# Two-layer graph network on one core: who issues the adjacency stores, and how the edges' fields and keys are laid out in memory

**Profile.** One profiled execution on the slowest core, in us unless ns is written; L12 is line 12 of the kernel. 1 busy time (PEld: TensorE's weight loads), 2 busy tenths in 40 slices (PEclk: granted clock), 3 DMA queues, 4 the chain that ended last, 5 costly groups with the idle time before them and its releaser, 6 DMA issues.

```text
span 7682.0 us, 96654 instructions
## 1 busy us (share of the span) xinstructions
PE 4338.9 (56%) x19868; PEld 3743.1 (49%) x19869; DVE 3895.8 (51%) x8771; ACT 417.4 (5%) x1409; POOL 4129.5 (54%) x4109
## 2 busy tenths in 40 slices
PE   4544534516677777755555544555554555554799
PEld 1433434415566666744444433444443444443699
DVE  7554545677745555435555534555543555553411
ACT  0111101110000000000000000000000000000100
POOL 2566657611066666656666666666665666666000
PEclk9555555558955555555555555555555555555899
DMA  2333454405522222222222212222222222222376
GB/s 64 108 115 111 124 127 125 124 23 154 159 62 63 63 63 63 58 54 64 63 64 64 65 50 65 64 65 64 64 61 55 63 65 64 64 64 51 149 270 238
DMA packets 540070, 671.65 MB, mean 87 GB/s; under 512 B 102862, under 2 KB 425131, under 8 KB 529996
## 3 DMA queue, kind: packets, MB, share of 16 engines
q0 software_dynamic: 143584, 320.73, 15.8%
q1 hardware_dynamic: 393026, 345.94, 14.6%
q10 hardware_dynamic: 3418, 4.48, 0.2%
HBM read 511.17 MB, written 160.80 MB: 87 GB/s over the span
## 4 chain that ended last, share of the span: by engine, by line
another core or an unknown queue 28%; DVE 24%; PE 19%; issue 18%; DVEq 4%; DMA 3%; POOL 2%; SPq 1%; ACT 1%; ACTq 0%; POOLq 0%; PEldq 0%; PEld 0%
PE ps L1101 6%; DVE gap L1180 5%; DVE U L1205 4%; PE ps L876 4%; DVE U L1145 3%; PE ps L888 3%; DVE gap L1164 2%; PE ps L989 2%; DMA U<-edge_fe 2%; POOL U L680 2%; DVEq L1164 1%; DVE gap L1168 1%; DVEq L1180 1%; DVE gap L1160 1%
## 5 line engine op out<-in xcount | busy, mean ns | idle before, releaser
L680 POOL DMA_INDIRECT U<-tab_f,stage x3224 | 3197.0, 992 | 2100.9 <-issue 950.5
L888 PE MATMUL ps<-U 128*125 128x128 f32 x8160 | 2130.8, 418 | 458.7 <-DVE U L1205 233.3
L888 PEld LDWEIGHTS ps<-U 128*125 128x125 f32 x8160 | 1731.2, 300 | 667.7 <-issue 667.2
L876 PE MATMUL ps<-gap 128*128 128x125 f32 x2816 | 842.8, 453 | 1742.1 <-DVE gap L1168 1010.8
L876 PEld LDWEIGHTS ps<-gap 128*128 128x128 f32 x2816 | 657.5, 324 | 1927.7 <-DVE gap L1168 1097.6
L1180 DVE SCALAR_TENSOR_TENSOR gap<-gap,U,ps 128x125 f32<-128x125 f32 x1408 | 487.8, 346 | 1856.3 <-remote 1572.1
L680 POOL DMA_INDIRECT U<-tab_he,stage x806 | 839.5, 1042 | 597.9 <-ACT stage L746 283.0
L1145 DVE TENSOR_TENSOR U<-dloc,iota_p 128x500 f32<-128x500 f32 x1225 | 835.1, 682 | 577.7 <-DMA U<-tab_f,stage 517.6
L989 PE MATMUL ps<-U 125*128 x1632 | 421.6, 440 | 669.2 <-ACT U L783 409.9
L989 PEld LDWEIGHTS ps<-U 125*128 125x128 f32 x1632 | 362.6, 327 | 728.8 <-issue 728.8
L1205 DVE TENSOR_TENSOR U<-U,ex_it 128x512 f32<-128x512 f32 x1020 | 705.9, 692 | 0.0
(11 more groups left out here) (241 smaller groups left out, 2463.4 us busy)
## 6 DMA issues: line engine op xcount, KB each, us to landing
adj<-gap SPq DMA_DIRECT2D x1408, 64.0 KB
edge_fe<-U SPq DMA_DIRECT2D x204, 256.0 KB
U<-edge_fe SPq DMA_DIRECT2D x204, 256.0 KB, 3.0
U<-tab_f,stage POOLq DMA_INDIRECT x3224
ex_it<-adj SPq DMA_DIRECT2D x30, 1600.0 KB, 6.2
U<-adj SPq DMA_DIRECT2D x30, 1600.0 KB, 6.2
fe_a<-adj SPq DMA_DIRECT2D x15, 1600.0 KB, 6.2
U<-tab_he,stage POOLq DMA_INDIRECT x806
```

The source lines that it names most:

```text
L680: pool.indirect_dma_start(to[:, k, j, :], None, table, bass.IndirectOffsetOnAxis(ap=stage[:, k, j:j + 1], axis=0)).then_inc(got[k], 16)
L876: mm = nc.tensor.matmul(ps[:, 7 * BANK + j * CELL:7 * BANK + (j + 1) * CELL], hot_p[:, k % 2, j, :], prod[:, k % 2, j, :], start=True, sto ...
L888: mm = nc.tensor.matmul(ps[0:BN, bass.ds(b * F, F)], hot[:, k, j, :], ga[:, k, j, :], start=False, stop=False, skip_group_check=True)
```

**Starting point.**

- time, median of 3 runs: 7711.03 us (7701.76 to 7712.64)
- the profiled execution's own time: 7684.18 us
- its span: 7682.0 us
- PE busy, share of the span: 4338.9 us, 56%
- GpSimd (POOL) busy: 4129.5 us, 54%
- VectorE (DVE) busy: 3895.8 us, 51%
- ScalarE (ACT) busy: 417.4 us, 5%
- TensorE's granted clock, mean of the span: 0.566
- chain that ended last: another core or an unknown queue / DVE / PE / issue: 28% / 24% / 19% / 18%
- indirect gathers of the message passes (line 680, from `tab_f`): x3224, 992 ns each
- adjacency stores (SyncE): x1408, 64.0 KB each
- field gathers for the window items (line 691): x33, 553.5 to 594.3 us
- key loads (lines 550 and 553): x32, 1086.4 to 1145.7 us

**Reference program.**

```python
fh = (h @ W_head.T); ft = (h @ W_tail.T); fe = (h @ W_ent.T)     # each as (n, 8, 16)
e = einsum('ehd,xhd->eh', leaky_relu(fh[src] * ft[dst], 0.2), attn) * log(deg)[dst] / 16
ex = exp(e - segment_max(e, dst)[dst]); a = ex / segment_sum(ex, dst)[dst]
f = fe
for _ in range(5):
    f = 0.85 * segment_sum(f[src] * a[:, :, None], dst) + 0.15 * fe
rst = f + h
x = x + relu(layer_norm(rst) @ W_ff1.T + b_ff1) @ W_ff2.T + b_ff2 + rst
# second layer, with self loops added and h = relu(layernorm(x))
norm = dinv[src] * w * dinv[dst]
for W, b in layers:                       # 3, relu between them
    h = segment_sum((h @ W)[src] * norm[:, None], dst) + b
x = x + h
```

**Patch.** The three sorted fields (`src`, `dst`, `edge_weight`) lie in one table with a row of 3 x 128 words for each tile of 128 edges, so one indirect DMA fetches all three fields of an item; this takes the place of three. The keys are stored in chunk order by eight DMAs, and a chunk is then loaded as one contiguous stretch for its eight partitions. The adjacency stores move from SyncE to ScalarE: each pass first stages four groups, and in the loop ScalarE stages group i + 4, loads both target addresses with one instruction sequence that has no bounds assertion, waits for the running sum of group i and issues its two stores.

```diff
         tab_f = dram("tab_f", (N_NODES, F))
-        srt = {n: dram("sorted_" + n, (TILES, P), d)
-               for n, d in (("src", I32), ("dst", I32), ("edge_weight", F32))}
+        FIELDS = ("src", "dst", "edge_weight")
+        srt = dram("sorted", (TILES, len(FIELDS), P), I32)
+        plain = [dram("sorted_" + n, (TILES, P), I32) for n in FIELDS]
         packed = [dram(f"packed{k}", (TILES * P, 4)) for k in range(SORT_PASSES)]
         item_bucket_d = dram("item_bucket_d", (KB * P,), I32)
-        item_key_d = dram("item_key_d", (KB * P, P))
+        item_key_d = dram("item_key_d", (CHUNKS, KB * P // CHUNKS, P))
...
         dst_allw = hT[:, 2 * TILES:3 * TILES]
-        row_raw = [U[:, k * KB * P:(k + 1) * KB * P].rearrange("p (k e) -> p k e", e=P) for k in range(3)]
-        row_i = [row_raw[0].bitcast(I32), row_raw[1].bitcast(I32), row_raw[2]]
+        row_all = U[:, 0:3 * KB * P].bitcast(I32).rearrange("p (k n) -> p k n", k=KB)
+        row_i = [row_all[:, :, n * P:(n + 1) * P] for n in range(2)]
+        row_w = U[:, 0:3 * KB * P].rearrange("p (k n) -> p k n", k=KB)[:, :, 2 * P:3 * P]
         row_f = [ga_flat[:, TILES + k * KB * P:TILES + (k + 1) * KB * P].rearrange("p (k e) -> p k e", e=P) for k in range(3)]
...
-        win_rows = [U[:, k * WIN_ITEMS:(k + 1) * WIN_ITEMS] for k in range(3)] + [raw[:]]
+        win_all = U[:, 0:3 * WIN_ITEMS].rearrange("p (k n) -> p k n", k=KW)
+        win_src, win_dst, win_wt = (win_all[:, :, n * P:(n + 1) * P] for n in range(3))
+        win_bkt = U[:, 3 * WIN_ITEMS:4 * WIN_ITEMS].rearrange("p (k e) -> p k e", e=P)
+        win_rows = [win_src, win_bkt, win_dst, win_wt]
+        win_to = [win_src, win_bkt, win_dst, raw[:].rearrange("p (k e) -> p k e", e=P)]
         win_tmp = [U[:, 3 * WIN_ITEMS + k * WINDOWS:3 * WIN_ITEMS + (k + 1) * WINDOWS] for k in range(3)]
-        assert 3 * WIN_ITEMS + 3 * WINDOWS <= 2 * NB * F and 3 * F + 2 * D_FF <= WIN_ITEMS
+        assert 4 * WIN_ITEMS <= 2 * NB * F and 3 * WIN_ITEMS + 3 * WINDOWS <= 2 * NB * F and 3 * F + 2 * D_FF <= WIN_ITEMS
...
-            in_rows = {n: a[n][0:TILES * P].rearrange("(p t) -> p t", p=P) for n in srt}
+            in_rows = {n: a[n][0:TILES * P].rearrange("(p t) -> p t", p=P) for n in FIELDS}
             sp.dma_start(dst_all, in_rows["dst"]).then_inc(dst_in, 16)
             sp.dma_start(dst_next, a["dst"][1:TILES * P + 1].rearrange("(p t) -> p t", p=P)).then_inc(dst_in, 16)
-            for n in srt:
-                sp.dma_start(srt[n].rearrange("(a t) e -> a (t e)", a=2),
-                             a[n][0:TILES * P].rearrange("(a n) -> a n", a=2)).then_inc(edges_copied, 16)
+            for k, n in enumerate(FIELDS):
+                of = a[n] if n != "edge_weight" else a[n].bitcast(I32)
+                sp.dma_start(srt[:, k, :], of[0:TILES * P].rearrange("(t e) -> t e", e=P)).then_inc(edges_copied, 16)
             sp.dma_start(h0[0:BN], nodes_of(a["x"])).then_inc(x_in, 16)
...
             sp.wait_ge(rows_ready, 3)
-            sp.dma_start(item_key_d.rearrange("(k p) e -> p k e", p=P), row_f[1]).then_inc(key_out, 16)
+            steps = P // CHUNKS
+            for n in range(steps):
+                sp.dma_start(item_key_d.rearrange("c (k n) e -> n c k e", n=steps)[n],
+                             row_f[1][n * CHUNKS:(n + 1) * CHUNKS]).then_inc(key_out, 16)
...
                     sp.wait_ge(win_cols, 4)
-                    sp.dma_start(cols_d, U[:, 0:3 * WIN_ITEMS]).then_inc(win_out, 16)
+                    for n in range(3):
+                        sp.dma_start(cols_d[:, n * WIN_ITEMS:(n + 1) * WIN_ITEMS].rearrange("p (k e) -> p k e", e=P),
+                                     win_to[n]).then_inc(win_out, 16)
                 if r0 == KEY_LOAD_AT:
-                    sp.wait_ge(key_out, 16)
-                    sp.wait_ge(win_out, 32)
-                    chunks = item_key_d.rearrange("(r c) e -> c r e", c=CHUNKS)
+                    sp.wait_ge(key_out, 16 * steps)
+                    sp.wait_ge(win_out, 64)
                     for c in range(CHUNKS):
-                        sp.dma_start(key[c * HEADS:(c + 1) * HEADS, :].rearrange("p (r e) -> p r e", e=P),
-                                     chunks[c, 0:CI - 1].partition_broadcast(HEADS)).then_inc(key_in, 16)
-                    for c in range(CHUNKS):
+                        own = item_key_d[c].rearrange("r e -> (r e)")
+                        sp.dma_start(key[c * HEADS:(c + 1) * HEADS, :],
+                                     own[0:KEY_MAIN].partition_broadcast(HEADS)).then_inc(key_in, 16)
                         sp.dma_start(key_last[c * HEADS:(c + 1) * HEADS, :],
-                                     chunks[c, CI - 1].partition_broadcast(HEADS)).then_inc(key_in, 16)
+                                     own[KEY_MAIN:L].partition_broadcast(HEADS)).then_inc(key_in, 16)
                 with sp.Fori(r0, r1) as r:
...
             sp.wait_ge(targets_ready, 1)
-            for n in range(HOPS):
-                if n:
-
-                    with sp.Fori(0, BUILD_ITERS) as r:
-                        for k in range(SLOTS):
-                            sp.wait_ge(acc_ready, r * SLOTS + (steps_before(n) + k + 2))
-                            for j in range(BG):
-                                to = sp.value_load(target[0:1, bass.ds(win_item(n, r, k, j), 1)], min_val=0,
-                                                   max_val=WINDOWS + WIN_SPARE - 1)
-                                sp.dma_start(adj[:, bass.ds(to, 1), :].rearrange("p w c -> p (w c)"),
-                                             win_acc[:, k, j, :]).then_inc(acc_out[k], 16)
-                if n < HOPS - 1:
-                    for k in range(BANKS):
-                        b0, b1 = bank_buckets(k)
-                        sp.wait_ge(sums_out, n * BANKS + k + 1)
-                        sp.dma_start(nodes_of(tab_f)[:, b0:b1], na[0:BN, b0:b1]).then_inc(table_out, 16)
+            for n in range(HOPS - 1):
+                for k in range(BANKS):
+                    b0, b1 = bank_buckets(k)
+                    sp.wait_ge(sums_out, n * BANKS + k + 1)
+                    sp.dma_start(nodes_of(tab_f)[:, b0:b1], na[0:BN, b0:b1]).then_inc(table_out, 16)
...
             pool.wait_ge(tiles_known, 1)
+            tiles = srt.rearrange("t n e -> t (n e)")
             for k in range(KB):
-                for name, to in zip(("src", "dst", "edge_weight"), row_i):
-                    pool.indirect_dma_start(to[:, k, :], None, srt[name],
-                                            bass.IndirectOffsetOnAxis(ap=item_t[:, k:k + 1], axis=0)).then_inc(rows_in, 16)
+                pool.indirect_dma_start(row_all[:, k, :], None, tiles,
+                                        bass.IndirectOffsetOnAxis(ap=item_t[:, k:k + 1], axis=0)).then_inc(rows_in, 16)
...
             for k in range(KW):
-                for name, to in zip(("src", "dst", "edge_weight"), (win_rows[0], win_rows[2], win_rows[3])):
-                    to = to[:, k * P:(k + 1) * P]
-                    pool.indirect_dma_start(to if name == "edge_weight" else to.bitcast(I32), None, srt[name],
-                                            bass.IndirectOffsetOnAxis(ap=win_t[:, k:k + 1], axis=0)
-                                            ).then_inc(win_rows_in, 16)
+                pool.indirect_dma_start(win_all[:, k, :].bitcast(I32), None, tiles,
+                                        bass.IndirectOffsetOnAxis(ap=win_t[:, k:k + 1], axis=0)).then_inc(win_rows_in, 16)
             for r0, r1 in cut(WIN_GATHER_AT, FULL_ITERS, ITERS):
...
+            def store_windows(s, r, k):
+
+                _, to = nc.values_load_multi_w_load_instructions(
+                    target[0:1, bass.ds(win_item(s, r, k), BG)], engines=(act.engine,), min_val=0,
+                    max_val=WINDOWS + WIN_SPARE - 1, skip_runtime_bounds_check_because=WHY_WINDOWS)
+                act.wait_ge(acc_ready, r * SLOTS + (steps_before(s) + k + 2))
+                for j in range(BG):
+                    act.dma_start(adj[:, bass.ds(to[j], 1), :].rearrange("p w c -> p (w c)"),
+                                  win_acc[:, k, j, :]).then_inc(acc_out[k], 16)
+
             def stage_pass(s):
-                with act.Fori(0, ITERS) as r:
-                    for k in range(SLOTS):
-                        act.wait_ge(groups_done, r * SLOTS + (s * GROUPS + k + 1))
-                        stage_group(r, k)
+                for k in range(SLOTS):
+                    act.wait_ge(groups_done, s * GROUPS + k + 1)
+                    stage_group(0, k)
+                for r0, r1 in cut(0, BUILD_ITERS, ITERS - 1):
+                    with act.Fori(r0, r1) as r:
+                        for k in range(SLOTS):
+                            act.wait_ge(groups_done, r * SLOTS + (s * GROUPS + SLOTS + k + 1))
+                            stage_group(r, k, SLOTS)
+                            if r0 < BUILD_ITERS:
```

(28 more changed lines are left out.)

**Outcome.** Faster: a run takes 0.59% less time than it did.

| | before | after |
|---|---|---|
| time, median of 5 runs | 7704.43 us (7701.76 to 7712.64) | 7663.81 us (7644.12 to 7667.42) |
| the profiled execution's span | 7682.0 us | 7665.3 us |
| ratio after to before | | 0.9941, 95% interval 0.993 to 0.9952 |

The change takes 41 us off. I had forecast 7610 us, 101 us off the 7711.03 us of the first three runs (the median of five is 7704.43), with a range of 7330 to 7850 us. The direction was right, the size was less than half. All ratios here are taken over executions in the chip's usual state; a slower one occurred once, in one of four executions of the kernel with short clears in every pass (7986.59 us).

The account below looks back on a forecast made before the run. The prediction took the build passes to hold most of the span, limited by slow sequencers while GpSimd gathers without pause. It summed 7711 - 30 (build passes) - 28 (window gathers) - 40 (keys) = 7613 us, predicting 7610, range 7330 to 7850.

Parts of the forecast that it names:

- the two costs of the move: Build passes: dropped assertion and register load against the rest put on ScalarE; taken to cancel, 30 us off over 704 groups.
- The picture behind it: Build passes: sequencers run slowly while GpSimd gathers without pause; a store instruction of 332 ns median takes up to 727.
- The window gathers, three to one: From 550 to 600 us: 11 field gathers of about 1.27 us in place of 33, 28 us less.
- the key term: From 1080 to 1150 us: key loads hold up SyncE's stores and so the gathers; contiguous keys give back 40 us.
- the early gathers: Early row gathers: they lie beside the layer norms and give nothing.
- The stated way to the other side: Build passes: ScalarE needs over 0.7 us more per group before staging, GpSimd starves, about 8130 us; slower given 0.25.

**Why the prediction was right in direction and wrong in size.**

The main cause of the outcome is that the largest forecast gain did not come, and a loss came that was not forecast. Keys stored in chunk order were forecast to give 40 us, and they landed only 8 us earlier, since each load still went to eight partitions; and the new copies of the fields made the start 14.4 us later, which the forecast left out. The stores are a small part of the pace whoever issues them: the kernel without any adjacency store takes 7626 us, 84 us less than before, and with only their issue moved to ScalarE it gains 0.2% (16 us).

What sets the pace of the build passes is GpSimd, which issues four gathers of 1.25 us for each group (5.0 us) and, after some twelve in a row, stands still for about 3 us because PE's results, and with them the staging of the next indices, have come late, by 7.6 us in the stretch shown. The change touches none of this.

Point by point:

- The forecast said that the build passes would gain little, 30 us, since the two costs of the move cancel. Right in kind: it was 15 us in the two traces, and 16 us by the times of the kernel with the stores alone moved. From the first gather to the last these passes took 5001.0 and 5004.4 us in the two kernels with stores on SyncE, and 4967.2 to 4985.9 in five with stores on ScalarE and the gathers untouched, so 15 to 37 us. The picture behind it, that the sequencers themselves run slowly while GpSimd gathers, was only half right: SyncE's instructions did stretch to 0.7 us in such stretches, but ScalarE, given the stores, issued each in 338 ns every time. What came late was PE's results: the semaphore events that ScalarE and VectorE wait for are themselves 7.5 and 6.6 us late, and both go on within 0.13 us of them.
- The window gathers, three to one: forecast 28 us, measured 22 us from the start of the first score group to their end, once the later start is taken off (371.3 us before, 349.6 after). Right, somewhat large; the same stretch took 371.3 to 386.3 us in three kernels with the old gathers and 338.5 to 352.3 in nine with the new ones.
- The step that failed is the key term. "Contiguous keys should give back 40 us" took the whole hold-up for a cost of many small pieces. The issues did shrink from 60 to 17 us, but the four stores behind them then held SyncE for 33.3 us in place of 2.4, and the keys landed only 8 us earlier, because each load still went to eight partitions and so left part of the DMA engines idle. From the first issue to the last landing the old loads took 55.7 to 65.0 us in three kernels and the new ones 56.3, with 51.5 to 62.3 in five others (and 38.7 and 47.9 in the two kernels that were timed when the kernel before took 7608 us). With one head of 16 chunks in a load, the same bytes landed in 22 us in place of 56, and the ratio fell from 0.9941 to 0.990, about 31 us. The Trainium skill, DMA: Bandwidth & Descriptors, section "Why a DMA increments its semaphore by 16 and not by 1", gives the rule: a DMA is spread over the largest number up to 16 that divides the slowest dimension on both sides. The traces agree, with a DMA share of 0.98 while the keys load in place of 0.64. So the hold-up was worth about what the forecast had said (8 and 31 us), and the spread over the engines, not the number of pieces, made most of it.
- A term was missing. The forecast looked at the early gathers, found them off the path (right: they ended 20 us earlier and gave nothing), and never priced the copies that fill the new table. As 782 rows each they held SyncE for 9 us apiece, so the weights were issued 25 us later and the first score group began 14.4 us later. By the same rule of the Trainium skill, 782 rows spread over two engines. The trace agrees: the engines' share is 0.14 while the copies run, which is 2.2 of 16, and was 0.81 with the old copies. With the copies cut into 16 stretches of 48 rows, the group began 17.7 us earlier.

In the traces: +14.4 at the start, -21.7 for the window gathers, +5.7 over the rest of the score pass (the keys' 8 us are in it), -2.4 over the softmax and pass 0, -15.2 in the build passes, and +2.5 behind them make -16.7 us of span. The medians differ by 41 us; two single profiled executions do not resolve that gap: the 23 runs of before on one chip spread over 29 us (7681.91 to 7711.12), and on one occasion its median was 7608.24. How the 41 us divide is therefore known only roughly.

The stated way to the other side, ScalarE starving GpSimd, did not come: its waits for staging were 222.9 us in the middle 1500 us after the change, 238.6 before.

What stays open is why PE's results are late while GpSimd issues gathers back to back. The profile models the ends of matmuls, so it does not say whether the matmuls end late or their signal does. The runs show that the lateness is there with no store in the loop, and that it is gone (0.13 us) with a clear of 256 words after every fourth gather or a wait for landing after every eighth, both of which cost more than they bring. The clear of 8 words after every fourth gather, the one that brings 59 us, leaves 40% of the results over 2 us late. They do not show which shared resource holds the results up.

**What to carry to other kernels.**

Take a suspected load out altogether before moving it to another engine: without any store the kernel ran only 1% faster (84 us), and moving their issue brought 16 us. When data get a new layout, price the DMAs that build it and look at their outermost dimension: with 782 rows on it the 16 DMA engines had a share of 0.14, with eight partitions 0.64, with sixteen 0.98, and the queue behind pays. When an engine that issues gathers without a pause is followed by everybody waiting at once, try a break of under 1 us in its loop, and measure more than one length: 0.99 us brought 59 us here, 1.20 us cost more than the lateness.

**What the runs showed of the hardware.**

- PE's results can come much later than its rows say: 7.6 us after the modelled end of the matmuls while GpSimd was in a burst of indirect gathers, 0.13 us with a clear of 256 words after every fourth gather. Its semaphore events in the trace are late with it, by 7.5 and 6.6 us. In the stretch after 12 gathers, ScalarE and VectorE both came free 1.4 to 2.4 us after the last gather.
- A clear of 8 words with a wait, 0.14 us long, holds the next gather back until 0.99 us after its start, and one of 256 words (0.34 us long) until 1.2 us after it; yet the first of them, once a group, made the kernel 0.8% faster than the changed one, and the second 4% slower than before.
- One issue can hold SyncE's sequencer for microseconds while earlier DMAs run: 9.0 us behind a copy of 782 rows of 512 bytes, 0.5 us when the same rows were cut into 16 stretches. Even then the first weight load, behind the load of `x`, was held 15.0 us, and 16.9 in the kernel before.
- Such a hold-up can move instead of going away: key loads that were issued in 17 us in place of 60 left the four stores behind them to take 33.3 us in place of 2.4.
